# One 512-column query projection instead of two of 256 columns, from the third group on

## The edit

For the groups m >= 2 the query projection is one accumulation of 12 products of 512 columns at the place of the first half, and nothing stands at the place of the second. ScalarE squares all four heads one after the other at the place of the first two. VectorE's rotary terms are still made in two pieces at their old places, but the first now waits for all four sums of squares. The wait of TensorE for the first half's rotary terms is gone. The groups 0 and 1 stay as they were.

```diff
--- before.py
+++ after.py
@@ -107,6 +107,10 @@
         def q_half(m, j):
 
             return q_banks(m)[j][0] if len(q_banks(m)) > 1 else ps_q[:, j * HPP * DIM:(j + 1) * HPP * DIM]
+
+        def q_projected(m, j):
+
+            return Q_PIECES * m + j + 1 if m < WHOLE_FROM else Q_PIECES * WHOLE_FROM + m - WHOLE_FROM + 1
 
         def score_banks(n, h):
 
@@ -561,7 +565,7 @@
                     act.wait_ge(wq_loaded[g % 2], 16 * (g // 2 + 1))
                 if g > 0 and i == 0:
 
-                    act.wait_ge(q_done, Q_PIECES * g)
+                    act.wait_ge(q_done, q_projected(g - 1, Q_PIECES - 1))
                 act.activation(w_hi[:, c, columns], w_raw[:, g % 2, c, columns], ACT.Copy).then_inc(wq_hi_done, 1)
 
             def wkv_high(g, j):
@@ -596,7 +600,7 @@
                 act.activation(pT_hi[:, c, :], turn_bank(p, c), ACT.Copy).then_inc(pT_hi_done, 1)
 
             def square_q(m, j):
-                act.wait_ge(q_done, Q_PIECES * m + j + 1)
+                act.wait_ge(q_done, q_projected(m, j))
                 for h in range(j * HPP, (j + 1) * HPP):
                     last = act.activation(squares[:, h, :], q_half(m, j)[:, (h % HPP) * DIM:(h % HPP + 1) * DIM], ACT.Square,
                                           accum_out=sum_sq[:, h:h + 1])
@@ -730,6 +734,8 @@
                     wo_high(p, 2)
                 if nxt:
                     square_q(m, 0)
+                    if m >= WHOLE_FROM:
+                        square_q(m, 1)
                 if cur:
                     exponent(n, 1)
                 if prev:
@@ -741,7 +747,7 @@
                     exponent(n, 2)
                 if m == 0:
                     copy_y()
-                if nxt:
+                if nxt and m < WHOLE_FROM:
                     square_q(m, 1)
                 if prev:
                     probs_high(p, 3)
@@ -879,7 +885,7 @@
                     dve.tensor_tensor(low, bank_pv, high.bitcast(F32), ALU.subtract).then_inc(oT_lo_done, 1)
 
             def rope_q(m, j):
-                dve.wait_ge(q_squared, Q_PIECES * m + j + 1)
+                dve.wait_ge(q_squared, Q_PIECES * m + (j if m < WHOLE_FROM else Q_PIECES - 1) + 1)
                 if j == 0 and m >= 1:
 
                     dve.wait_ge(q_roped, q_turns(m))
@@ -1182,16 +1188,17 @@
                 project(ps_kv[:, 0:KVW], slice(QW, QW + KVW), kv_done, wait_for_chunk)
 
             def project_q(m, j):
+                if m >= WHOLE_FROM:
+                    if j == 0:
+                        project(ps_q[:, :], slice(0, QW), q_done, lambda c: wait_for_query_weight(m, c))
+                    return
+
                 def wait_for_chunk(c):
 
                     if m == 0:
                         wait_for_query_weight(0, j * HC + c)
                     elif j == 0:
                         wait_for_query_weight(m, c)
-
-                if j > 0 and len(q_banks(m)) == 1:
-
-                    pe.wait_ge(q_terms, Q_PIECES * m + j)
                 project(q_half(m, j), slice(j * HPP * DIM, (j + 1) * HPP * DIM), q_done, wait_for_chunk)
 
             def turn_probs(p, c):
@@ -1400,6 +1407,7 @@
 O_PIECES = 2
 HPO = QPG // O_PIECES
 Q_PIECES = 2
+WHOLE_FROM = 2
 HPP = QPG // Q_PIECES
 VN_SLOTS = 3
 WARM_BEFORE_X, WARM_AFTER_X, WARM_BEFORE_SCORES = 8, 2, (3, 5)
```

## The program it belongs to

```python
x = x + einsum('bij,bkj->bik', x, weight[adapter_ids])
q, k, v = x @ Wq.T, x @ Wk.T, x @ Wv.T          # 32, 8, 8 heads of 128
q, k = rope(rmsnorm(q, q_norm_w)), rope(rmsnorm(k, k_norm_w))
k_all, v_all = concat(cached, new)              # 640 keys
probs = softmax(mask(q @ k_all.T * SCALE))
x = x + (probs @ v_all) @ Wo.T
```

## The kernel as it stood

| what | before |
|---|---|
| median of 3 runs | 179.42 us (179.1 to 179.58) |
| span of the profiled execution, slowest core | 188.2 us |
| span and mean granted clock of core 0 in it | 175.5 us, 0.990 |
| span and mean granted clock of core 3 in it | 188.2 us, 0.830 |
| TensorE busy (slowest core) | 92% |
| TensorE weight loads | 82% |
| VectorE busy | 75% |
| ScalarE busy | 66% |
| GpSimd busy | 74% |
| chain that ended last | TensorE 71%, VectorE 11%, DMA 11%, GpSimd 2% |

### Profiler output for the unedited kernel

The page is one execution under the profiler, slowest core; times in us unless marked ns, Lnnn a source line. Parts: engine busy times, 40 slices in busy tenths (PEclk is TensorE's granted clock), DMA queues, the critical chain, the costliest instruction groups (busy, mean ns, idle before and its releaser), DMA issues.

```text
span 188.2 us, 3018 instructions; the slowest of 8 cores (175.4 to 188.2 us)
## 1 busy us (share of the span) xinstructions
PE 173.7 (92%) x985; PEld 154.6 (82%) x985; DVE 141.1 (75%) x316; ACT 124.2 (66%) x328; POOL 138.7 (74%) x151
## 2 busy tenths in 40 slices
PE   6529988899998999999999999999999999999993
PEld 2229867778796899889988999899989998988891
DVE  2542899969999799787788778877887776578541
ACT  2302789369684968698678876887688755676440
POOL 3870179759998999988599959995999697862050
PEclk9856999678888888888888888888888888888888
DMA  2599979999995073569990576051004100320001
GB/s 45 88 298 329 317 211 258 328 311 330 271 240 199 0 251 112 198 195 250 322 323 31 188 207 166 0 164 59 3 2 139 84 0 3 110 115 0 3 0 56
DMA packets 12943, 29.19 MB, mean 155 GB/s; under 512 B 1024, under 2 KB 5632, under 8 KB 11904
## 3 DMA queue, kind: packets, MB, share of 16 engines
q1 hardware_dynamic: 10704, 22.55, 39.5%
q0 software_dynamic: 1792, 6.29, 11.1%
q10 hardware_dynamic: 432, 0.16, 0.5%
HBM read 27.69 MB, written 1.31 MB: 154 GB/s over the span
## 4 chain that ended last, share of the span: by engine, by line
PE 71%; DVE 11%; DMA 11%; POOL 2%; issue 1%; ACT 1%; DVEq 0%
PE ps_early L1207 5%; PE ps_early L1234 5%; PE ps_late L1169 5%; PE ps_early L1227 5%; DMA w_raw<-qkv_w_t 5%; PE ps_early L1228 5%; PE ps_late L1170 5%; PE ps_late L1171 5%; PE ps_out L1274 4%; PE ps_out L1278 4%; PE ps_out L1275 4%; DMA probs<-adapter_w_t,adapter_at 4%; DVE w_lo L834 4%; PE ps_scores L1153 4%; PE ps_scores L1140 4%; PE ps_scores L1145 4%
## 5 line engine op out<-in xcount | busy, mean ns | idle before, releaser
L415 POOL TENSOR_SCALAR probs<-probs,row_inv 128x640 f32<-128x640 f32 x32 | 36.3, 1133 | 6.7 <-DVE row_inv L866 6.5
L858 DVE CUSTOM_DVE_ANT_0 probs<-ps_scores,mask,rstd 128x640 f32<-128x640 f32 x28 | 24.7, 881 | 12.7 <-PE ps_scores L1153 12.4
L588 ACT ACTIVATE probs<-probs,lowest 128x640 f32<-128x640 f32 x32 | 26.6, 831 | 9.7 <-DVE lowest L858 9.7
L409 POOL TENSOR_TENSOR wo_lo<-wo_raw,wo_hi 128x512 fp32r<-128x512 f32 x16 | 20.5, 1290 | 15.8 <-ACT wo_hi L583 15.8
L1169 PE MATMUL ps_late<-w_lo,yT_hi 128*128 128x256 f32 x88 | 27.5, 312 | 2.2 <-DVE w_lo L834 1.9
L1171 PE MATMUL ps_late<-w_hi,yT_lo 128*128 128x256 f32 x88 | 26.7, 304 | 0.0
L1170 PE MATMUL ps_late<-w_hi,yT_hi 128*128 128x256 f32 x88 | 26.7, 304 | 0.0
L583 ACT ACTIVATE wo_hi<-wo_raw 128x512 fp32r<-128x512 f32 x32 | 18.9, 627 | 4.6 <-PE ps_out L1278 4.6
L1169 PEld LDWEIGHTS ps_late<-w_lo,yT_hi 128*128 128x128 f32 x88 | 19.2, 218 | 3.4 <-DVE w_lo L834 2.3
L565 ACT ACTIVATE w_hi<-w_raw 128x512 fp32r<-128x512 f32 (+1 forms) x36 | 18.6, 581 | 1.0 <-DMA w_raw<-qkv_w_t 1.0
L1171 PEld LDWEIGHTS ps_late<-w_hi,yT_lo 128*128 128x128 f32 x88 | 19.3, 219 | 0.0
(11 more groups left out here) (175 smaller groups left out, 489.8 us busy)
## 6 DMA issues: line engine op xcount, KB each, us to landing
wo_raw<-out_w_t SPq DMA_DIRECT2D x8, 1024.0 KB, 9.0
w_raw<-qkv_w_t SPq DMA_DIRECT2D x7, 1024.0 KB, 11.7
w_raw<-qkv_w_t SPq DMA_DIRECT2D x8, 512.0 KB, 8.4
w_raw<-qkv_w_t POOLq DMA_DIRECT2D x2, 512.0 KB, 8.9
kt_turned<-kt_raw SPq DMA_DIRECT2D x1, 1024.0 KB, 4.5
probs<-x_t SPq DMA_DIRECT2D x1, 256.0 KB, 5.7
out<-out_sb SPq DMA_DIRECT2D x2, 128.0 KB, 1.8
kv_raw<-kv_cache,kv_at POOLq DMA_INDIRECT x8, 8.4
```

The lines of the kernel that those rows point to most:

```text
L409: pool.tensor_tensor(wo_lo[:, h, :], wo_raw[:, g % 2, h, :], wo_hi[:, h, :].bitcast(F32), ALU.subtract).then_inc(wo_lo_pool, 1)
L415: pool.tensor_scalar(row, row, row_inv[:, n % 2, h:h + 1], 1.0, ALU.mult, ALU.mult).then_inc(normed, 1)
L588: act.activation(row, row, ACT.Exp, bias=lowest[:, n % 2, h:h + 1], scale=-1.0, accum_out=row_sum[:, n % 2, h:h + 1]).then_inc(exp_done, 1)
L858: dve.tensor_tensor_reduce(probs[:, s, h, :].rearrange("p (j k) -> p j k", j=2), score_banks(n, h)[:, :, 0:KHALF], mask[:, :].rearrange("p ...
```

## Forecast, written ahead of the run

TensorE was taken as the bound where the change acts. Six steps at 1 us, less 0.7 us, plus something for groups whose cached keys are turned first, made about +5 us: 184.3 us, range 179.6 to 188.0 us.

## Measured

The kernel now needs 5.2% more time.

| what | before | after |
|---|---|---|
| time, median of all runs timed together (6 each) | 179.5 us | 189.32 us |
| median of the undisturbed runs | 179.42 us | 188.75 us |
| range of the undisturbed runs | 179.1 to 180.12 us | 187.92 to 189.41 us |
| ratio after to before | | 1.0518, 95% interval 1.0471 to 1.0565 |
| core 0, span and mean granted clock | 175.5 us, 0.990 | 186.5 us, 0.973 |

The ratio is 9.3 us on 179.4 us. In part of the executions of every kernel here, the profiled one of before among them, some cores run at a mean clock of 0.81 to 0.87 and take longer, so every ratio is that of undisturbed runs, and the traces are compared on core 0, which was undisturbed in each.

The account below looks back on a forecast made before the run.

Parts of the forecast that it names:

- Where the change acts TensorE runs without a gap, so its waits are the end's.: Changed groups: each microsecond TensorE must wait is one at the kernel's end; on core 0 the other engines stand close behind.
- Twelve wide products save 0.12 us a group, the dropped wait nothing.: TensorE's query projection: 2.76 us instead of 2.88 us, 0.7 us over six groups; dropping the rotary-terms wait gains nothing.
- ScalarE comes 1.8 us later, and GpSimd with it.: ScalarE's list: projection ends 1.3 us later, two more squares add about 0.5 us, delaying the `wo_hi` copy GpSimd needs.
- GpSimd's sum then holds TensorE before it turns the queries, 1 us a step.: GpSimd's sum `roped`, with 0.05 us slack, passes nearly all 1.8 us to TensorE; counted as 1 us a step.
- the predicted path: Delay of 1.8 us from ScalarE's squares through the late `wo_hi` copy and GpSimd's sum `roped` to TensorE's turning of queries.
- A shifted overlap gives back 0.6 us or more.: GpSimd's multiplication on that path took 1.76 us against a mean of 1.13 us; shifted overlap may return 0.6 us or more.
- About 5 us in all.: Whole kernel: six steps at 1 us, less 0.7 us, plus something for groups whose cached keys are turned first.

## Review

### Why the prediction had the direction and missed the size

**The main cause.** The kernel became slower because VectorE, which had 0.2 us to spare in a step of 17.7 us, stands idle for 1.5 to 2.1 us in each changed step after the first, ahead of its first rotary products, until ScalarE has squared all four heads. On core 0 the fourth and the fifth changed step, with 1.8 us of it, went from 17.7 to 19.3 us. The chain that ended last runs there from the wide products over the squares through VectorE's list, and GpSimd is not on it. With the whole projection and its readers at the later place, wait for all four sums included, that hole was 0.4 us and the steps were 17.7 us again (VectorE's own work was 0.9 us shorter there as well). A second cause is TensorE's clock: in the first changed step TensorE stood still for 3.1 us, was then granted 0.52 to 0.62 for the stretches up to 66 us, and that step took 23.7 us instead of 20.5 us; with idle products in the hole the clock stayed at 1.00 and it took 20.8 us. So 2.8 us of the 3.2 us there go with the clock.

How well VectorE's time explains a step of core 0 is seen when its busy time and its wait for the squares are put beside the step (the fourth changed one, all in us):

```
kernel                                   busy   hole   busy+hole   step
before                                   17.50   -      17.50      17.70
changed                                  17.47  1.8     19.27      19.30
a subtraction moved into the hole        17.59  1.2     18.79      18.80
a wo_hi copy moved ahead of the squares  16.59  1.8     18.39      18.70
two accumulations of 256 columns         17.47  2.1     19.57      19.60
readers put back                         17.49  1.3     18.79      18.80
all at the second place                  16.58  0.4     16.98      17.73
```

In the fourth row 0.3 us more is VectorE's wait for scores. In the last row VectorE has slack, and TensorE, busy for 17.63 us, sets the step. The second changed step, which lost only 0.5 us, fits too: before, VectorE was busy for all of its 18.40 us, and after for 17.43 us with a hole of 1.52 us, together 18.95 us. One subtraction at its start, `wo_lo`, took 2.38 instead of 3.59 us and paid for part of the hole.

**"Where the change acts TensorE runs without a gap, so its waits are the end's."** Half of the picture. It was busy for 17.51 of 17.70 us, and VectorE for 17.50. Only TensorE was asked what would hold it; VectorE, just as full, was called standing close behind and left out of the sum. That is the step that failed: the squares' delay was followed through ScalarE and GpSimd alone, and the wait that it makes in VectorE's list was put at nothing. It measured 1.8 us, and lengthened the step by 1.6 us. The page of before could mislead here: it shows a core at a clock of 0.83, where TensorE had 71% of the chain and VectorE 11%. On core 0 it was 41% and 34%.

**"Twelve wide products save 0.12 us a group, the dropped wait nothing."** The twelve took 2.75 us (89.79 to 92.54 us), as reckoned. With two accumulations of 256 columns at the same place the 24 products took 3.03 us (125.40 to 128.43 us), and the later steps 19.6 instead of 19.3 us; there the wide form gains 0.3 us a step, because its end starts the squares. The dropped wait had indeed cost nothing: on core 0 no product waited for the rotary terms before, only weight loads did, for 0.7 us in all.

**"ScalarE comes 1.8 us later, and GpSimd with it."** Right, and it is why the direction was right: GpSimd's wait for the `wo_hi` copy, the high part of the output weights, went from 0.35 to 2.23 us in the third changed step, and is 1.9 us in the later ones.

**"GpSimd's sum then holds TensorE before it turns the queries, 1 us a step."** Not the path that ended last. TensorE was held earlier, 1.05 us for `pT_lo`, the low part of the turned probabilities, and 0.3 us for the scores' reader, both VectorE's work, and by then GpSimd's sum was ready just in time: it ended at 101.06 us, TensorE turned it at 101.12 us, and a weight load waited 0.2 us for it. With the copy moved ahead of the squares, GpSimd's wait for it went, and VectorE's hole of 1.8 us and TensorE's wait of 1.1 us stayed. So the predicted path was late by almost as much as VectorE's, and had VectorE been free it might have held TensorE; no run shortens VectorE's path and leaves GpSimd's as it was.

**"A shifted overlap gives back 0.6 us or more."** Not in the changed kernel: the multiplication took 1.77 us after 1.76 us, and GpSimd's busy time was 16.7 us a step after 16.8 us. The overlap does count on the other side: with the copy moved ahead, VectorE's instructions took 16.6 instead of 17.5 us, as a subtraction fell from 1.56 to 0.79 us once GpSimd's sum no longer ran beside it.

**"About 5 us in all."** It was 9.3 us. The term of 1 us a step was 1.6 to 1.9 us in the third to fifth changed steps: nearly the whole 1.8 us of the delay, without the discount for a shifted overlap. That it is so close to the 1.8 us is in part luck, for it came over another engine. No term stood for the clock, which cost 2.8 us in the first changed step on core 0. The forecast of 184.3 us and the upper end of 188.0 us were both too low.

The first changed step is not core 0's alone. It took 22.3 to 23.8 us on the eight cores of the changed kernel, each with a lowered clock, and 20.8 to 21.1 us on all eight with the idle products in. Two things lengthened TensorE's hole: the twelve products of the second half, 1.4 us, no longer stood ahead of it, and two subtractions of VectorE ahead of `pT_lo` took 3.8 us in all instead of 3.3 us. As an estimate from the rows that makes 1.5 us before into 3.4 us, where 3.1 us were measured. With two accumulations of 256 columns the products were gone as well, but the same subtractions took 1.7 us, and TensorE waited for 1.05 us only.

What stays open: which of the two engines waits for the other there, and why (beside the subtractions of 3.8 us GpSimd's multiplication took 0.81 us, beside those of 1.7 us it took 1.76 us); how much a step would lose by GpSimd's path alone; and what the idle products are worth in the time itself. They took 3.0 us off core 0 and 2.3 us off the median of the undisturbed cores, but only about 1.1 us off the ratio of the times, where two undisturbed runs of that kernel stand against four of the change.

### What to carry to other kernels

Before a wait is made to cover more, sum the busy time of every engine over one step of the stretch, on a core with an undisturbed clock, and not over the span: VectorE's 85% over core 0's span was 99% of a step, and the page of a core at 0.83 showed 75%. In the list of an engine that is full, a wait costs nearly its whole length: 1.8 us made the step 1.6 us longer. If products and readers must be merged, the later of their two places was the cheaper one here, 182.9 us instead of 188.7 us, though still 4.4 us above the kernel before, run beside it. And a long hole of TensorE can be dearer than its length: after the same hole of 2.5 us, cores that kept the clock took 20.5 us for the step, and cores that lost it 21.7 to 21.9 us.

### What was not expected of the hardware

- A hole of 3.1 us in TensorE's work was followed by 4 us at a granted clock of 0.52 and 4 us at 0.62. With ten idle products in it, the clock stayed at 1.00. The Trainium skill, "TensorE: Matmul & The Clock Gate", section "What's actually happening", states that the throttled clock is the default and activity releases it; the run with idle products agrees.
- The length of a hole alone does not say whether the clock falls. With the `wo_hi` copy moved ahead of the squares, all eight cores had the same wait of 2.5 us: four stayed at 1.00, and four fell to 0.57 to 0.61 over the next stretch of 4 us. With the whole projection at the second place, seven of the eight cores show a stretch of 0.74 or less after a wait of 1.7 to 2.1 us, and one stayed at 1.00 throughout.
- A VectorE subtraction with two SBUF inputs (128x512) took 0.68, 0.79 or 1.56 us, in the latter two by when GpSimd's sum beside it ended. The time in which it makes no headway counts as busy in the profile: the same 35 instructions were 17.5 or 16.6 us.
- Two products of 256 columns take 0.24 us and one of 512 takes 0.23 us at a clock of 1.00, so the wide form by itself hardly shortens TensorE's work here: twelve wide ones took 2.75 us, 24 narrow ones 2.88 us in two places (estimated from 0.12 us each).
